# Masked query and key copies moved from GpSimd to ScalarE, and the local values weighed per head in four 32-column groups of TensorE

**Profiler page.** How to read it: one execution, slowest core, us unless ns; L and a number is a source line. 1 busy time by engine, 2 the same in 40 slices (tenths; PEclk the granted TensorE clock), 3 DMA queues, 4 the chain that set the end, 5 groups by cost and what they waited for, 6 DMA issues and landing times.

```text
span 429.8 us, 9042 instructions
## 1 busy us (share of the span) xinstructions
PE 358.0 (83%) x2732; PEld 318.0 (74%) x2732; DVE 259.3 (60%) x784; ACT 174.0 (40%) x484; POOL 196.9 (46%) x255
## 2 busy tenths in 40 slices
PE   0796697998779998988699889899999999989920
PEld 0585676776769977777577655799999999889920
DVE  5627678947521147789787896686766444344316
ACT  1613333333245554443455585233333444334404
POOL 8304043586715555659131224545554886453220
PEclk9958889998969999999899996899999999999985
DMA  7780000010106421000101123877877989788327
GB/s 244 266 265 0 2 0 2 2 37 13 38 12 203 148 55 71 0 2 2 50 28 71 52 61 106 255 244 222 252 250 232 292 273 284 225 248 275 119 72 239
DMA packets 33198, 56.02 MB, mean 130 GB/s; under 512 B 4192, under 2 KB 11680, under 8 KB 33152
## 3 DMA queue, kind: packets, MB, share of 16 engines
q1 hardware_dynamic: 28704, 46.14, 34.2%
q0 software_dynamic: 3872, 8.27, 5.8%
q10 hardware_dynamic: 576, 1.05, 0.7%
HBM read 46.59 MB, written 8.85 MB: 129 GB/s over the span
## 4 chain that ended last, share of the span: by engine, by line
PE 48%; issue 17%; POOL 11%; DVE 9%; another core or an unknown queue 5%; ACT 5%; DMA 3%; ACTq 1%; SPq 1%; DVEq 0%; POOLq 0%
PE bank L1328 12%; PE bank L1310 6%; POOL shared L468 5%; PE bank L1093 3%; PE bank L1107 3%; PE bank L1337 3%; PE bank L1051 3%; PE bank L1035 2%; DVE rden L1772 2%; POOL shared L474 2%; PE bank L883 2%; PE bank L1023 2%; PE bank L889 2%; DMA cb<-in_cb 1%
## 5 line engine op out<-in xcount | busy, mean ns | idle before, releaser
L1328 PE MATMUL bank<-kf,shared 128*128 128x128 f32 x624 | 77.5, 278 | 0.0
L1328 PEld LDWEIGHTS bank<-kf,shared 128*128 128x128 f32 x624 | 74.9, 195 | 0.4
L572 POOL DMA_INDIRECT y_rows<-rows,to x39 | 38.5, 988 | 55.3 <-DVE rows L1824 52.6
L678 ACT ACTIVATE shared<-bank 128x512 f32<-128x512 f32 (+2 forms) x48 | 26.6, 554 | 72.1 <-PE bank L1051 44.7
L1051 PEld LDWEIGHTS bank<-shared 128*128 128x128 f32 x344 | 46.3, 203 | 11.8 <-issue 6.3
L1051 PE MATMUL bank<-shared 128*128 128x128 f32 x344 | 49.5, 288 | 6.4 <-ACT shared L678 5.1
L566 POOL DMA_INDIRECT rows<-xn_rows,from x39 | 38.0, 974 | 20.4 <-issue 11.3
L1817 DVE SCALAR_TENSOR_TENSOR we<-bank,bcol,we 128x128 f32<-128x128 f32 x78 | 23.7, 345 | 37.6 <-ACT we L857 21.5
L857 ACT ACTIVATE we<-bank,bcol 128x128 f32<-128x128 f32 x78 | 24.5, 365 | 52.2 <-PE bank L1328 24.9
L1557 DVE TENSOR_REDUCE rmax<-bank 128x8 f32<-128x512 f32 (+2 forms) x48 | 30.0, 624 | 25.9 <-PE bank L1008 23.1
L1310 PE MATMUL bank<-xtT,shared 128*128 128x128 f32 x312 | 41.6, 276 | 1.4 <-DVE kf L1796 0.7
(11 more groups left out here) (258 smaller groups left out, 698.8 us busy)
## 6 DMA issues: line engine op xcount, KB each, us to landing
shared<-in_w1s SPq DMA_DIRECT2D x39, 512.0 KB
shared<-in_w1s SPq DMA_DIRECT2D x39, 256.0 KB
we<-in_we SPq DMA_DIRECT2D x8, 514.0 KB
xn_rows<-xn SPq DMA_DIRECT2D x12, 256.0 KB, 2.3
x<-in_x SPq DMA_DIRECT2D x4, 256.0 KB, 3.6
y_rows<-kf POOLq DMA_DIRECT2D x4, 256.0 KB, 6.0
w1s<-in_w1s SPq DMA_DIRECT2D x2, 512.0 KB, 8.2
xn<-y_rows SPq DMA_DIRECT2D x4, 256.0 KB, 3.7
```

The lines of the kernel that those rows point to most:

```text
L572: pool.indirect_dma_start(out=y1_rows, in_=ysb[:, i % 4, :], in_offset=None, out_offset=bass.IndirectOffsetOnAxis(ap=to1[:, i:i + 1].bitca ...
L678: act.activation(probT[:, g % 2, 0:wide], bank[2 + g % 2][:, 0:wide], ACT.Exp).then_inc(s_exp, 1)
L1328: mm = pe.matmul(bank[(1, 3)[(k - 1) % 2]][:, P * f:P * f + P], wglb[:, (k - 1) % 4, a, P * f:P * f + P], zT2[:, (k - 1) % 2, a, :], start ...
```

**Timings so far.**

| what | value |
|---|---|
| time, median of 3 | 427.73 us (427.41 to 430.56) |
| the profiled execution's own time | 431.96 us, span 429.8 us |
| attention of layer 0 with its experts | about 20 to 240 us of the span |
| TensorE busy (matmul) | 358.0 us, 83% |
| VectorE, ScalarE, GpSimd busy | 259.3, 174.0, 196.9 us |
| chain that ended last | PE 48%, issue 17%, POOL 11%, DVE 9%, ACT 5% |

**Reference program.**

```python
def _local_window_attn(Q, K, V):            # H = 16, D = 8, W = 32
    Qb = Q.reshape(B, H, nb, W, D)
    Kw = concatenate([Kp[:, :, :-1], Kp[:, :, 1:]], axis=3)   # 64 keys for each window
    Vw = concatenate([Vp[:, :, :-1], Vp[:, :, 1:]], axis=3)
    sc = einsum('bhnid,bhnjd->bhnij', Qb, Kw) / sqrt(D)
    p = softmax(where(mask, sc, -inf), axis=-1)
    return einsum('bhnij,bhnjd->bhnid', p, Vw)
local = _local_window_attn(Q, K, V)
out = gl * local + gr * remote              # gates from Q
x = x + out @ w_out + expert_ffn(layernorm(x))
```

**Modification.** The four masked copies of the queries and the two of the keys of each chunk after the first are made by ScalarE, straight from the PSUM banks where TensorE left the projections; GpSimd makes none. The values are stored per head and window with 9 columns (8 features and the constant for the sum), and each local product of 128 x 128 columns becomes four, one per head: 32 columns of probabilities as the stationary operand, 18 moving columns (two windows of 9), result rows 32·hh to 32·hh+31. The copy out of PSUM moves 72 columns where it moved 264, and the division is one VectorE instruction over 128 partitions in place of four over 32.

```diff
-        qd_flat, kd_flat, vd_flat = part(2, NB, HG, WIN), part(2, 2, WIN + CH), part(2, NP2, 4, P)
+        qd_flat, kd_flat, vd_flat = part(2, NB, HG, WIN), part(2, 2, WIN + CH), part(2, NP2, 4, 2 * HG * VW)
-        vd = vd_flat.rearrange("p (r g c) -> p r g c", r=2, c=P)
+        vd = vd_flat.rearrange("p (r g b h c) -> p r g b h c", r=2, b=2, h=HG, c=VW)
...
-            def split_heads(n):            # GpSimd
-                r = n % 2
-                pool.wait_ge(s_qT, n + 1)
-                if n >= 2:
-                    pool.wait_ge(s_S, U * (n - 2) + UL)
-                for hh in range(HG):
-                    pool.tensor_scalar(qd[:, r, :, hh, :], qT[:, r, :].rearrange("p (b i) -> p b i", i=WIN), c("mine", 4)[:, hh:hh + 1], None,
-                                       ALU.mult).then_inc(s_qd, 1)
-                if n == 1:
-                    return
-                pool.wait_ge(s_kT, n + 1)
-                for u in range(2):
-                    pool.tensor_scalar(kd[:, r, u, :], kT[:], c("mine_u", 2)[:, u:u + 1], None, ALU.mult).then_inc(s_kd, 1)
...
                 act.copy(qT[:, n % 2, :], bank[6][:, 0:CH]).then_inc(s_qT, 1)
+                if n >= 2:
+                    act.wait_ge(s_S, U * (n - 2) + UL)
+                if n:
+                    for hh in range(HG):
+                        act.activation(qd[:, n % 2, :, hh, :], bank[6][:, 0:CH].rearrange("p (b i) -> p b i", i=WIN), ACT.Copy,
+                                       scale=c("mine", 4)[:, hh:hh + 1]).then_inc(s_qd, 1)
...
             def keys(n):
-                if n == 1:
-                    act.wait_ge(s_heads0, 6)
-                elif n >= 3:
-                    act.wait_ge(s_kd, 2 * (n - 2))
-                act.copy(kT[:], bank[7][:, 0:WIN + CH]).then_inc(s_kT, 1)
+                if n >= 2:
+                    act.wait_ge(s_S, U * (n - 2) + UL)
+                for u in range(2):
+                    act.activation(kd[:, n % 2, u, :], bank[7][:, 0:WIN + CH], ACT.Copy, scale=c("mine_u", 2)[:, u:u + 1]).then_inc(s_kd, 1)
...
-                    act.copy(vd[rows, n % 2, :, 64 * blk:64 * blk + 32], bank[6][rows, :].rearrange("p (g c) -> p g c", c=32)).then_inc(s_vd, 1)
+                    act.copy(vd[rows, n % 2, :, blk, :, 0:HD], bank[6][rows, :].rearrange("p (g h c) -> p g h c", h=HG, c=HD)).then_inc(s_vd, 1)
...
-                         bank[4 + g % 2][:].rearrange("p (u b x) -> p u b x", u=2, b=4)[:, :, :, 0:33]).then_inc(s_ol, 1)
+                         bank[4 + g % 2][:, 0:8 * VW].rearrange("p (u b x) -> p u b x", u=2, b=4)).then_inc(s_ol, 1)
...
             def gates(n):                  # TensorE
-                pe.wait_ge(s_kT, min(n + 2, NC))
+                pe.wait_ge(s_kd, 2 * min(n + 1, NC - 1))
...
                 for i in range(groups(g)):
-                    v_ = vd[:, n % 2, 4 * (u // 2 * 2 + i % 2) + u % 2 * 2 + i // 2, :] if u < UL else gvd[REPS[n % NCH]][:, P * i:P * i + P]
-                    mm = pe.matmul(bank[4 + g % 2][:, P * i:P * i + P], probT[:, g % 2, P * i:P * i + P], v_, start=True, stop=True)
+                    if u >= UL:
+                        mm = pe.matmul(bank[4 + g % 2][:, P * i:P * i + P], probT[:, g % 2, P * i:P * i + P], gvd[REPS[n % NCH]][:, P * i:P * i + P],
+                                       start=True, stop=True)
+                        continue
+                    at = 4 * (u // 2 * 2 + i % 2) + u % 2 * 2 + i // 2
+                    for hh in range(HG):
+                        mm = pe.matmul(bank[4 + g % 2][32 * hh:32 * hh + 32, 2 * VW * i:2 * VW * i + 2 * VW].rearrange("p (b c) -> p b c", b=2),
+                                       probT[:, g % 2, P * i + 32 * hh:P * i + 32 * hh + 32], vd[:, n % 2, at, :, hh, :], start=True, stop=True)
                 mm.then_inc(s_pv, 1)
...
-            def local_heads(n, heads):
-                for hh in heads:
-                    rows = slice(32 * hh, 32 * hh + 32)
-                    last = dve.tensor_tensor(att[rows], oall[n % 2][rows, :, HD * hh:HD * hh + HD], rsum[rows].unsqueeze(2).broadcast_to([32, NB * 4, HD]), ALU.mult)
-                if HG - 1 in heads:
-                    last.then_inc(s_att, 1)
+            def local_heads(n):
+                dve.tensor_tensor(att, oall[n % 2][:, :, 0:HD], rsum[:].unsqueeze(2).broadcast_to([P, NB * 4, HD]), ALU.mult).then_inc(s_att, 1)
...
                 shift(g + 2)
+                if n and n != FFN0_AFTER + 1:
+                    remote_out(n - 1, 1)
+                shift(g + 3)
                 if n == 0:
                     choose_expert()
-                elif n != FFN0_AFTER + 1:
-                    remote_out(n - 1, 1)
-                shift(g + 3)
```

More of the change, by code:

```diff
@@ L238, in part @@
             return shared[:, at:at + n]
-        qd_flat, kd_flat, vd_flat = part(2, NB, HG, WIN), part(2, 2, WIN + CH), part(2, NP2, 4, P)
+        qd_flat, kd_flat, vd_flat = part(2, NB, HG, WIN), part(2, 2, WIN + CH), part(2, NP2, 4, 2 * HG * VW)
         qd = qd_flat.rearrange("p (r b h i) -> p r b h i", r=2, b=NB, h=HG)
         kd = kd_flat.rearrange("p (r u s) -> p r u s", r=2, u=2)
-        vd = vd_flat.rearrange("p (r g c) -> p r g c", r=2, c=P)
+        vd = vd_flat.rearrange("p (r g b h c) -> p r g b h c", r=2, b=2, h=HG, c=VW)
         att_flat, attT_flat = part(NB, 4, HD), part(NB, WIN)
         shifted, probT = (part(2, 512).rearrange("p (r n) -> p r n", r=2) for _ in range(2))
-        oall_flat = [part(NB, 4, 33), sb("oall1", [P, NB * 4 * 33])[:]]
-        oall = [o.rearrange("p (g c) -> p g c", c=33) for o in oall_flat]
+        oall_flat = [part(NB, 4, VW), sb("oall1", [P, NB * 4 * VW])[:]]
+        oall = [o.rearrange("p (g c) -> p g c", c=VW) for o in oall_flat]
         gqx = part(S)
@@ L313, in program @@
         s_qd, s_kd, s_gkd, s_gvd = (sem(n) for n in ("qd_ready", "kd_ready", "gkd_ready", "gvd_ready"))
-        s_heads0, s_kd1 = sem("first_heads_split"), sem("second_keys_split")
+        s_heads0 = sem("first_heads_split")
         s_S, s_max, s_sub, s_tr, s_exp, s_pv, s_ol, s_or = (sem(n) for n in (
@@ L451, in _ @@
                 rows = slice(64 * blk, 64 * blk + 64)
-                pool.memset(vd_flat.rearrange("p (g c) -> p g c", c=P)[rows, :, 64 * blk + 32], 2.0).then_inc(s_preset, 1)
+                pool.memset(vd[rows, :, :, blk, :, HD].rearrange("p r g h -> p (r g) h"), 2.0).then_inc(s_preset, 1)
             def windows(n):
@@ L531, in _ @@
                     windows(n + 1)
-                    split_heads(n + 1)
                 if n in (BACK, BACK + 1):
@@ L635, in queries, with first_keys @@
                 act.copy(qT[:, n % 2, :], bank[6][:, 0:CH]).then_inc(s_qT, 1)
+                if n >= 2:
[4 more added lines that the diff above has]
+                                       scale=c("mine", 4)[:, hh:hh + 1]).then_inc(s_qd, 1)
                 at = n % NCH * CH
                 act.copy(gqx[0:64, at:at + CH], bank[6][0:64, CH:2 * CH]).then_inc(s_gq, 1)
+            def first_keys():
+                act.copy(kT[:], bank[7][:, 0:WIN + CH]).then_inc(s_kT, 1)
             def keys(n):
-                if n == 1:
-                    act.wait_ge(s_heads0, 6)
-                elif n >= 3:
-                    act.wait_ge(s_kd, 2 * (n - 2))
-                act.copy(kT[:], bank[7][:, 0:WIN + CH]).then_inc(s_kT, 1)
-            def second_keys():
-                act.wait_ge(s_kT, 2)
+                if n >= 2:
+                    act.wait_ge(s_S, U * (n - 2) + UL)
                 for u in range(2):
-                    act.activation(kd[:, 1, u, :], kT[:], ACT.Copy, scale=c("mine_u", 2)[:, u:u + 1]).then_inc(s_kd1, 1)
+                    act.activation(kd[:, n % 2, u, :], bank[7][:, 0:WIN + CH], ACT.Copy, scale=c("mine_u", 2)[:, u:u + 1]).then_inc(s_kd, 1)
             def latents(n):
@@ L730, in _ @@
             act.wait_ge(s_k, 1)
-            keys(0)
+            first_keys()
             normalise(3)
@@ L746, in _ @@
                 act.wait_ge(s_k, n + 2)
-                if n == 1:
-                    act.wait_ge(s_kd1, 2)
                 if more:
@@ L755, in _ @@
                 if n == 0:
-                    second_keys()
                     gate_exp(0, tb[:], ta[:])
@@ L995, in local_scores @@
                         pe.wait_ge(s_qd, 4 * n)
[L996 to L999, removed]
+                        pe.wait_ge(s_kd, 2 * n)
                 mask = "first" if u == 0 and n % NCH == 0 else "local"
@@ L1565, in local_sums @@
                 dve.wait_ge(s_ol, UL * n + UL)
-                own(dve.reciprocal(rsum[:], oall[n % 2][:, :, 32]))
-            def local_heads(n, heads):
-                for hh in heads:
-                    rows = slice(32 * hh, 32 * hh + 32)
-                    last = dve.tensor_tensor(att[rows], oall[n % 2][rows, :, HD * hh:HD * hh + HD], rsum[rows].unsqueeze(2).broadcast_to([32, NB * 4, HD]), ALU.mult)
-                if HG - 1 in heads:
-                    last.then_inc(s_att, 1)
```

(13 more changed lines are left out.)

**Outcome.** The kernel now needs 2.2% less time.

| | before | after |
|---|---|---|
| median of 10 | 429.83 us (424.31 to 436.19) | 419.05 us (415.24 to 423.17) |
| ratio | | 0.9775, 95% interval 0.9722 to 0.9828 |
| profiled execution, span | 431.96, 429.8 us | 421.18, 419.4 us |
| busy PE, DVE, ACT, POOL | 358.0, 259.3, 174.0, 196.9 us | 343.5, 238.6, 181.1, 156.8 us |

The change is 2.3% faster by the ratio, which compares fast executions only and so differs a little from the quotient of the two medians. One thing in the description of the kernel has to be put right first: a local unit is four windows with half of the heads, and one call of the score products serves two units, so the 16 instructions of 1.05 us in the earlier trace rows are the scores of two units, not of one.

The account below looks back on a forecast made before the run. TensorE was taken to set the pace, nearly all products back to back; 427.7 - 4 (GpSimd) - 3 - 2 (VectorE) + 1 (ScalarE) + 3 (weighing) gave 422.7 us, predicted as 423.0 us, range 411 to 438.

Parts of the forecast that it names:

- the gain of 5 us: VectorE's division, one instruction for four of 648 ns per chunk: 3 us of TensorE's waits, 2 us after the last chunk.
- the loss of 3 us: Weighing on TensorE: a local unit's 32 small instructions take 1.15 us against 1.06 us, 3 us lost over 32 units.
- GpSimd's relief: Masked copies off GpSimd: worth only TensorE's waits behind it, at most 6.9 us, taken as 4 us gained.
- ScalarE's five more copies: ScalarE gains five copies net, some 371 ns each per chunk, before an exponential TensorE needs later: 1 us lost.
- the rival: Weighing's small instructions keep 66 ns, a unit takes 2.1 us, about 453 us; slower by over 1% had chance 0.27.

**Why the prediction was right, and which of its terms were not.**

The forecast was 423.0 us, 4.7 us less than the 427.7 us known then, in a range of 411 to 438 us; measured were 419.05 us against 429.83 us, ratio 0.9775 (0.9722 to 0.9828), so the direction and the range were right and the gain less than half of the real one by the medians. That the sum came so near is in part luck: the masks alone brought about three times what was counted for them, and two terms whose reasons did not hold, the gain of 5 us and the loss of 3 us, stood with opposite signs.

**The main cause.** The gain comes from taking the masked copies of queries and keys off GpSimd. Done alone, that took 417.11 us against 428.86 us, ratio 0.9767 (0.9713 to 0.9822), as much as the whole change. VectorE's new order in chunk 0, done alone, gave 0.992 (0.9871 to 0.9969). The product of probabilities and values head by head (the weighing), done alone, gave 1.004 (0.9996 to 1.0083), and the whole change without it took 416.16 us, no more than with it. How much of the gain lies in each part of the program rests on single profiled executions.

**GpSimd's relief, counted as 4 us of at most 6.9 us.** This is the step that failed, and it failed by its size. The bound was the sum of TensorE's waits that the trace puts down to GpSimd, 3.1 us for masked keys and 3.8 us for latent keys. Only the first went with the masks; the second was 4.3 us afterwards. Yet the masks alone brought 11.8 us by the medians. The bound left out three things that hang on a busy GpSimd without bearing its name:
- VectorE slowed beside it. A VectorE instruction of 8 columns took 1.24 us beside GpSimd's addition and 0.17 us without; TensorE's wait of 3.61 us at 210 us stood in the trace under VectorE's name and fell to 0.76 us when only the masks were moved. From the start of that chunk to layer 1's first logits the kernel got 4.2 us shorter.
- The clock after a wait. Behind that wait of 3.61 us the score products took 1.91 us at a granted clock of 0.50, the 1.2 GHz level; behind 0.76 us they took 1.05 us at 1.00. The lower clock did not follow every such wait, as told below.
- What GpSimd does next. Its gathers of rows for the experts queued behind the masked copies, and while they ran the other engines stood for part of the time. The kernel before had a wait of TensorE of 5.1 us there, put down to ScalarE and the largest between 60 and 230 us; the forecast said that the rest was nearly all products back to back. With the masks alone moved it was gone, and chunks 2 to 5 took 93.5 us against 98.4 us. The gathers cost the kernel before 12.3 us (417.63 us with plain loads in their place) and the kernel with masks and order changed, but not the weighing, 6.8 us (416.16 against 409.40 us). That it is their place beside the other work that counts was not tried by itself.

**ScalarE's five more copies, counted as 1 us lost.** They take 483 ns each and not 371 ns, and no wait of TensorE for ScalarE grew with the masks alone: for the turned remote values it was 1.1 us there, 1.7 us before. No loss of this kind is seen.

**The division and copy out, counted as 5 us gained.** They came with the weighing, and the weighing alone, with them in it, was 1.5 us slower by the medians. TensorE's waits for VectorE's subtraction, of which 3 us were to go, were 3.9 us with it and 4.1 us before. No run had the division apart from the products, so its own worth stays open.

**The weighing, counted as 3 us lost, with 1.15 us per unit.** The number of the whole is near (416.16 us without it, 419.05 us with it), but by luck: a gain and a larger loss stood behind it, and the forecast had neither. A unit of 32 small instructions takes 0.45 us, not 1.15 us and not 1.06 us; the rival, in which small instructions keep 66 ns each and the time is 453 us, falls with it. (The 16 score instructions from which the 66 ns were taken serve two units and not one; per instruction that changes nothing.) With the row gathers replaced by plain loads of the same bytes the weighing is worth 8.8 us by the times (409.40 us without, 400.57 us with it), 4.1 us by the ratios to the kernel before. But beside the gathers of chunks 2 and 3 TensorE gets its instructions in handfuls with gaps of up to 1.15 us; the two stretches take 26.9 and 28.4 us, and 18.5 and 17.6 us with plain loads. The gathers cost 6.8 us without the weighing and 18.5 us with it. The forecast gave no thought to how many instructions a stretch has to be fed.

Together with the weighing, moving the masks gained nothing here: chunks 2 to 5 took 102.6 us with the weighing alone and 103.1 us with both. In the changed kernel GpSimd began its gathers at 74 us, 2 us ahead of two units of small products, of which the second was caught and took 7.5 us. With the weighing alone, and the masks still made by GpSimd, these units were over before the gathers began at 82 us, and the one unit beside them kept 0.45 us; TensorE then stood for 4.0 us at another place.

**Not priced at all: VectorE's order in chunk 0.** It was in the diff. The trace before had a wait of TensorE of 2.78 us for the subtraction behind the choice of the experts, and 5.5 us at a granted clock of 0.50 behind that wait. Done alone, the new order was worth 5.3 us by the medians and 3.4 us by the ratio.

Open: by what way a gather holds up TensorE's instructions. VectorE and ScalarE stood beside the gathers too, VectorE once for 5.9 us with its maximum ready, so the cause need not lie in TensorE. Shown is that the gaps come and go with the row-by-row form of the transfer at equal bytes; whether its many packets or GpSimd's making of them is what stands in the way was not tried.

**What to carry to other kernels.**

The waits that a trace puts down to an engine are no upper bound for what relieving it brings: look also for the instructions of a neighbour that take several times their usual length beside it, for what it does next, and for stretches at the lower clock behind each wait. Ask of each single long wait what it is, whatever engine it is put down to. Cutting a product into many small ones pays where instructions arrive freely (0.45 us against 1.06 us here) and costs where row gathers run at the same time; an attempt to keep the two apart in time was not made here and would be the next to try. And price each piece of a change by itself, the reordered lines too: here a piece that looked like housekeeping gave 0.8%, and one of the two that the change is named for gave nothing.

**What the runs showed of the hardware that was not expected.**

- Small products in four column groups follow each other much faster than thought. Two units in a row in the kernel after:

```profile
37.36 0.74 PE L1038 MATMUL bank<-shared 128*32 128x18 f32 x64
```

  64 instructions in 0.74 us, of which the last takes 0.184 us (the median of one), is (0.74 - 0.184) / 63 = 9 ns from one start to the next. The Trainium skill's page "TensorE: Matmul & The Clock Gate", section "Back-to-back issue gap", gives about 25 ns as the floor for products of up to 64 columns, and does not speak of column groups there. The measurement is below it and decides; whether the four column groups running side by side are the reason was not tried.

- Row gathers hold up the engines beside them. Sixteen gathers of 128 rows cost 18.5 us in a kernel with four times as many small products in each local unit, and 12.3 and 6.8 us in two with large ones, of which the second started them earlier (71.7 and 93.9 us against 88.3 and 109.4 us).

- The length of a wait alone does not tell the clock behind it. A wait near 1.4 us left the granted clock at 1.00, and one of 1.88 us at the same place in another version was followed by 6.3 us at 0.53. A wait of 2.78 us was followed by 5.5 us at 0.50 in the kernel before, and by 1.00 in the profile of the kernel with plain loads, whose code is the same up to there. Two waits of 2.67 us had 1.00 behind them, one of 3.61 us had 0.50.
